# A fifth quarter of room for the states of a selective scan, and C's rows split in place

## The chip, the cores and the metric

The program runs on one core of a Trainium2 chip. The metric is the device time of one execution in microseconds, shown as the median of several runs. A profiled execution of the same program gives the trace from which all rows below are read. The engines are TensorE (PE in the rows, PEld for its weight loads), VectorE (DVE), ScalarE (ACT), GpSimd (POOL) and SyncE (SP), which here only issues DMAs (SPq).

## What is computed

Two transformer-like layers on 4096 tokens of width 256: attention and a mixture of 64 experts, then a selective state-space layer ("mamba") and a small mixture of 8 experts. The change touches the state-space layer alone. Cut to that:

```python
def _L1_attn_ref(x, in_proj_w, conv_w, conv_b, dt_w, dt_b, B_proj_w, C_proj_w, A_log, D_param, out_proj_w):
    ...
    xs = jax.nn.silu(xc).transpose(0, 2, 1)                      # 512 channels
    dt = jax.nn.softplus(jnp.einsum('bld,ed->ble', xs, dt_w) + dt_b)
    Bp = jnp.einsum('bld,nd->bln', xs, B_proj_w)                 # 16 states
    Cp = jnp.einsum('bld,nd->bln', xs, C_proj_w)
    A = -jnp.exp(A_log)

    def step(h, inp):
        dt_t, B_t, x_t, C_t = inp
        a = jnp.exp(dt_t[..., None] * A)
        b = dt_t[..., None] * B_t[:, None, :] * x_t[..., None]
        h = a * h + b
        y_t = jnp.einsum('bdn,bn->bd', h, C_t)
        return (h, y_t)
    ...
    y = ys.transpose(1, 0, 2) + D_param * xs
    y = y * jax.nn.silu(z)
    return jnp.einsum('ble,de->bld', y, out_proj_w)
```

## The kernel before

The whole network is one program of stages, with a barrier between them. The stage in question is `mamba` (tiles named `mb_...`). It holds the 512 channels as four quarters of 128 partitions (`KI` = 4, index m) and walks the 4096 tokens in eight chunks of 512 (`NCH`, `CH`, index c). In each chunk the 16 states (`NS`, index n) are done one after the other; g = 16c + n counts all 128 of them. Every engine has its own program, written out by hand in the order in which it runs; semaphores alone tie the engines together.

For a state g:

- GpSimd makes `gain` (L1924, `make_gain`): dt times x times B, all four quarters in one instruction, in one of two buffers. It waits until the scans of state g-2 have ended. B's row comes by a DMA of SyncE (L1718, `load_b`), whose issue waits for the gain of state g-2.
- ScalarE makes `decay` (L1854, `decays`): exp of dt times A, one quarter at a time, in one of two PSUM buffers. It also keeps the last column of the state (L1859, `keep_last`), once all four scans have ended.
- VectorE runs four scans along the tokens (L1970, `scan`), one a quarter, into the tile `h`, and then multiplies all of `h` by C in one instruction (L1978, `times_c`), into one of two buffers of `ch`.
- TensorE spreads the next state's C over the partitions (L1774, `spread_c`), and adds `ch` to the output in PSUM (L1782, `add`).

`h` has room for exactly one state. So the first scan of state g waits for two things of state g-1: `ch_ready`, which `times_c` counts up when it has ended, and `last_ready` of `keep_last`. The other three scans wait for their `decay` only; `times_c` waits for the last scan through `h_ready`.

Some work is spread over the states of a chunk. VectorE adds the output projection of the chunk before (L1992, `add_out`) between `times_c` of n = 12 and the scans of n = 13, and again between n = 14 and n = 15. Right after the scans of n = 0 it closes the chunk before (L1985, `finish`, four instructions), which waits for TensorE's last `add` of that chunk. TensorE has a further job of eight matmul records at n = 1, 3, 5, 7, 9, and from the second chunk on at 11 and 13.

C reaches TensorE as three bf16 parts. ScalarE copies the product with B's and C's weights into `bc` (L1813, `copy_bc`, at n = 2 for the next chunk). SyncE stores its first 16 rows, B's, to DRAM (L1710, `store_b`, counted by `b_stored`). GpSimd splits it at n = 4 (`split_c`, L1894 to L1904): first part, rest into `bc_rest`, second part, third part, two copies. Behind it at the same n stands a gating step (L1932, `gate`), from the second chunk on one each at n = 2, 3, 4, 5. SyncE's loads of z (L1725) wait for these gates: between `load_b` of n = 5 and of n = 6 stand two of them, for the gates of n = 4 and n = 5.

Of the kernel before, what the change touches and what calls it, by code (L numbers as in the profile page):

```python
# [21 lines left out]
ACT = mybir.ActivationFunctionType  # L22
AX_X = mybir.AxisListType.X

P = 128
# [3 lines left out]
CH = 512  # L29
# [1579 lines left out]
def mamba(nc, w, xs_t, z_dram, x_t):  # L1609
# [10 lines left out]
    with Stage(nc, "mb") as s:  # L1620
# [10 lines left out]
        dtx = s.sb("dtx", [P, 2, KI, CH])  # L1631
        mag = s.sb("mag", [P, 2, CH])
        bc = s.sb("bc", [P, CH])
        bc_rest = s.sb("bc_rest", [BC, CH])
        bc_mid = s.sb("bc_mid", [BC, CH], BF16)
        bc_low = s.sb("bc_low", [BC, CH], BF16)
        c_part = s.sb("c_part", [BC, 2, CH], BF16)
        b_row = s.sb("b_row", [P, RING, CH])
        gain = s.sb("gain", [P, 2, KI, CH])
        h = s.sb("h", [P, KI, CH])  # L1640
        ch = s.sb("ch", [P, 2, KI, CH])
        last = s.sb("last", [P, NS, KI])
        z = s.sb("z", [P, 2, CH])
# [34 lines left out]

        def cols(c):
            return slice(c * CH, (c + 1) * CH)  # L1680

        order = [("bc", 0, 0)]
        for c in range(NCH):
# [17 lines left out]
        with s.block() as block:  # L1701
# [39 lines left out]
            @block.tensor  # L1741
            def _(pe):
                pe.wait_ge(w_loaded, 16 * 8)

                def rate(dst, c, m):
                    for k in range(KI):
                        mm = pe.matmul(dst, w_dt[:, k, m * P:(m + 1) * P], xs_t[:, k, cols(c)],
                                       start=(k == 0), stop=(k == KI - 1))
                    return mm

                def spare_bank(job):
                    kind, c, m = job
                    number = job_number[job]
                    if number >= 1:
                        pe.wait_ge(misc_free, number)
                    if kind == "bc":
                        for k in range(KI):
                            mm = pe.matmul(misc[:], w_bc[:, k, :], xs_t[:, k, cols(c)], start=(k == 0), stop=(k == KI - 1))
                    elif kind == "rate":
                        mm = rate(misc[:], c, m)  # L1760
                    else:
                        pe.wait_ge(gated, (c + 1) * KI)
                        for k in range(KI):
                            mm = pe.matmul(misc[:], w_out[:, k, m * P:(m + 1) * P], xs_t[:, k, cols(c)],
                                           start=(k == 0), stop=(k == KI - 1))
                    mm.then_inc(misc_full, 1)

                def spread_c(g):
                    c, n = divmod(g, NS)
                    if n == 0:  # L1770
                        pe.wait_ge(c_ready, c + 1)
                    if g >= 1:
                        pe.wait_ge(ch_ready, g)
                    pe.matmul(ps_c[:], sel[:, n, :], c_part[:, c % 2, :], start=True, stop=True).then_inc(c_spread, 1)  # L1774

                def add(g):
                    c, n = divmod(g, NS)
                    pe.wait_ge(ch_ready, g + 1)
                    if n == 0 and c >= 1:
                        pe.wait_ge(y_done, c)  # L1780
                    for m in range(KI):
                        mm = pe.matmul(ps_y[:, m, :], ident[:], ch[:, g % 2, m, :], start=(n == 0), stop=(n == NS - 1))  # L1782
                    mm.then_inc(y_added, 1)

                spare_bank(("bc", 0, 0))
                for m in range(KI):
                    rate(ps_y[:, m, :], 0, m).then_inc(first_rate, 1)
                pe.wait_ge(sel_ready, 1)
                spread_c(0)
                for g in range(STATES):  # L1790
                    c, n = divmod(g, NS)
                    if job_at(c, n):
                        spare_bank(job_at(c, n))
                    if g + 1 < STATES:
                        spread_c(g + 1)
                    if g == 0:
                        pe.wait_ge(softplus_step, 4 * KI)
                    add(g)
                for m in range(KD):
                    spare_bank(("out", NCH - 1, m))  # L1800

            @block.scalar
            def _(act):
# [52 lines left out]

                def keep_last(g):
                    act.wait_ge(h_ready, g * KI + KI)
                    act.activation(last[:, g % NS, :], h[:, :, CH - 1], ACT.Copy).then_inc(last_ready, 1)  # L1859

                copy_bc(0)
                for m in range(KI):
# [23 lines left out]
            def _(pool):  # L1886
                def split_c(c):

                    at = c * 5
                    part = c_part[:, c % 2, :]  # L1890
                    pool.wait_ge(bc_copied, c + 1)
                    if c >= 2:
                        pool.wait_ge(c_spread, (c - 1) * NS)
                    pool.tensor_copy(part, bc[0:BC, :]).then_inc(bc_step, 1)  # L1894
                    pool.wait_ge(bc_step, at + 1)
                    pool.tensor_tensor(bc_rest[:], bc[0:BC, :], part, ALU.subtract).then_inc(bc_step, 1)
                    pool.wait_ge(bc_step, at + 2)
                    pool.tensor_copy(bc_mid[:], bc_rest[:]).then_inc(bc_step, 1)
                    pool.wait_ge(bc_step, at + 3)
                    pool.tensor_tensor(bc_low[:], bc_rest[:], bc_mid[:], ALU.subtract).then_inc(bc_step, 1)  # L1900
                    pool.wait_ge(bc_step, at + 4)
                    pool.tensor_copy(c_part[BOTH:2 * BOTH, c % 2, :], bc_mid[BOTH:2 * BOTH, :]).then_inc(bc_step, 1)
                    pool.wait_ge(bc_step, at + 5)
                    pool.tensor_copy(c_part[2 * BOTH:3 * BOTH, c % 2, :], bc_low[2 * BOTH:3 * BOTH, :]).then_inc(c_ready, 1)  # L1904
                    pool.wait_ge(c_ready, c + 1)
# [45 lines left out]
            @block.vector  # L1951
            def _(dve):
                dve.memset(last[:], 0.0).then_inc(zeroed, 1)
                dve.wait_ge(w_loaded, 16 * 8)
                dve.tensor_copy(sel[:], sel_f32).then_inc(sel_ready, 1)
                dve.wait_ge(a_exp, 1)
                dve.tensor_scalar(a_col[:], a_col[:], -1.0, None, ALU.mult).then_inc(a_ready, 1)
                dve.wait_ge(zeroed, 1)
                dve.wait_ge(sel_ready, 1)

                def scan(g):
                    c, n = divmod(g, NS)
                    dve.wait_ge(gain_ready, g + 1)
                    if g >= 1:
                        dve.wait_ge(last_ready, g)
                        dve.wait_ge(ch_ready, g)
                    for m in range(KI):
                        i = g * KI + m
                        dve.wait_ge(decay_ready, i + 1)
                        dve.tensor_tensor_scan(h[:, m, :], decay[:, i % 2, :], gain[:, g % 2, m, :],  # L1970
                                               last[:, n, m:m + 1], ALU.mult, ALU.add).then_inc(h_ready, 1)

                def times_c(g):
                    dve.wait_ge(c_spread, g + 1)
                    dve.wait_ge(h_ready, (g + 1) * KI)
                    if g >= 2:
                        dve.wait_ge(y_added, g - 1)
                    dve.tensor_tensor(ch[:, g % 2], h[:], ps_c[:].unsqueeze(1).to_broadcast([P, KI, CH]),  # L1978
                                      ALU.mult).then_inc(ch_ready, 1)

                def finish(c):
                    dve.wait_ge(y_added, (c + 1) * NS)
                    for m in range(KI):
                        x_c = xs_t[:, m, cols(c)]
                        st = dve.scalar_tensor_tensor(out=x_c, in0=x_c, scalar=skip[:, m:m + 1], in1=ps_y[:, m, :],  # L1985
                                                      op0=ALU.mult, op1=ALU.add)
                    st.then_inc(y_done, 1)

                def add_out(c, m):
                    dve.wait_ge(misc_full, job_number["out", c, m] + 1)  # L1990
                    x_c = x_t[:, m, cols(c)]
                    dve.tensor_tensor(x_c, x_c, misc[:], ALU.add).then_inc(misc_free, 1)  # L1992

                for g in range(STATES):
                    c, n = divmod(g, NS)
                    scan(g)
                    if n == 0 and c >= 1:
                        finish(c - 1)
                    times_c(g)
                    job = job_at(c, n - 1)  # L2000
                    if job and job[0] == "out":
                        add_out(job[1], job[2])
                finish(NCH - 1)
                for m in range(KD):
                    add_out(NCH - 1, m)
# [460 lines left out]
```

## Time and profile before

| | us |
|---|---|
| median of 3 runs | 4368.28 |
| lowest and highest of them | 4365.59, 4369.07 |
| the profiled execution | 4370.27 |
| its span, first to last instruction | 4368.5 |
| first scan of the state-space stage | 3142.0 |
| last `times_c` of it | 4117.2, took 2.29 |

The span is what the rows' times count from: a time such as 3523.84 is microseconds after the first instruction. The two stamps of the stage bound the stretch in which VectorE works through the 128 states. In the timeline of one engine, instructions of the same line that follow each other are one row with their count; the brackets give the engine's idle time ahead of the row and what ended it. A row's end is its start plus its length, and where the next row starts before that end the two overlapped.

### The profile page before, as it was taken

How to read it: one execution, taken by the hardware profiler on the slowest of the kernel's cores; microseconds unless marked ns; L12 is line 12 of the kernel's file. 1: busy time of each engine (PE TensorE's matmuls, PEld its weight loads, DVE VectorE, ACT ScalarE, POOL GpSimd, SP SyncE). 2: the span in 40 equal slices, each digit the busy share in tenths (PEclk: the TensorE clock that was granted, in tenths of full speed). 3: DMA queues.
4: the chain of work that ended last, by engine and by line, in shares of the span. 5: the costliest groups of instructions: out<-in, count | busy, mean ns of one | idle time of the engine just before them, and what ended most of it. 6: DMA issues, size and time to landing. Idle time of an engine off the chain costs nothing. (4 is left out here: it accounts for less than half of the span.)

```text
span 4368.5 us, 61372 instructions
## 1 busy us (share of the span) xinstructions
PE 3790.6 (87%) x19899; PEld 1921.3 (44%) x19906; DVE 2985.5 (68%) x3917; ACT 2359.4 (54%) x4824; POOL 2263.8 (52%) x2624
## 2 busy tenths in 40 slices
PE   8699999999999999962999999968677877777699
PEld 2333333333333333311988888843223333332266
DVE  4568788788878878832443333337499999999743
ACT  3477777777777777750443333326444444444243
POOL 2434544544413212305777777778377777777400
PEclk8899999999999999985999999979889989898899
DMA  5632232221222121212999999975211111111000
GB/s 181 193 95 70 74 81 54 83 70 48 57 68 58 38 72 51 52 31 84 340 332 326 326 323 324 301 251 204 68 40 41 46 45 44 44 44 44 26 29 25
DMA packets 239649, 511.41 MB, mean 117 GB/s; under 512 B 48525, under 2 KB 118051, under 8 KB 233100
## 3 DMA queue, kind: packets, MB, share of 16 engines
q1 hardware_dynamic: 195676, 422.92, 30.7%
q0 software_dynamic: 39056, 76.24, 5.8%
q10 hardware_dynamic: 4608, 8.39, 0.5%
q8 instruction: 162, 2.65, 0.3%
q14 instruction: 147, 1.20, 0.1%
HBM read 411.17 MB, written 104.60 MB: 118 GB/s over the span
## 5 line engine op out<-in xcount | busy, mean ns | idle before, releaser
L764 DVE TENSOR_REDUCE attn_part_max<-attn_score_q 128x2 f32<-128x1024 f32 (+1 forms) x1152 | 1297.7, 1161 | 306.2 <-PE attn_score_q L1007 203.7
L906 ACT ACTIVATE attn_prob<-attn_score 128x512 f32<-128x512 f32 (+3 forms) x2304 | 1158.2, 565 | 392.2 <-PE attn_score L1045 388.0
L1045 PE MATMUL attn_score<-attn_q_rows,attn_k_rows 99*128 99x512 bf16 (+3 forms) x2304 | 744.8, 364 | 4.1 <-ACT attn_prob L906 4.1
L1924 POOL TENSOR_TENSOR mb_gain<-mb_dtx,mb_b_row 128x2048 f32<-128x2048 f32 x128 | 579.0, 4526 | 248.8 <-DVE mb_h L1970 219.4
L1970 DVE TENSOR_TENSOR_SCAN mb_h<-mb_decay,mb_last,mb_gain 128x512 f32<-128x512 f32 x512 | 615.3, 1264 | 56.3 <-POOL mb_gain L1924 34.4
L1063 PE MATMUL attn_acc<-attn_prob,attn_v_all 128*32 128x512 f32 (+3 forms) x4608 | 624.2, 569 | 6.7 <-DVE attn_part_max L764 4.1
L1854 ACT ACTIVATE mb_decay<-mb_dt,mb_a_col 128x512 f32<-128x512 f32 x512 | 351.8, 687 | 483.0 <-DVE mb_h L1970 482.8
L1782 PE MATMUL mb_ps_y<-mb_ch,mb_ident 128*128 128x512 f32 x1024 | 544.4, 682 | 3.9 <-DVE mb_ch L1978 3.9
L1007 PE MATMUL attn_score_q<-attn_k_rows,attn_q_rows 96*128 96x512 bf16 x1792 | 534.6, 379 | 10.6 <-DVE attn_v_all L755 6.2
L1045 PEld LDWEIGHTS attn_score<-attn_q_rows,attn_k_rows 99*128 99x128 bf16 x2304 | 216.1, 96 | 649.9 <-ACT attn_prob L906 415.6
L1297 PE MATMUL exp_ps_h<-exp_x_k,exp_w_gu 128*128 128x128 f32 x3840 | 483.5, 276 | 0.0
L1297 PEld LDWEIGHTS exp_ps_h<-exp_x_k,exp_w_gu 128*128 128x128 f32 x3840 | 456.6, 193 | 0.1
L1261 DVE TENSOR_TENSOR exp_h_a<-exp_act_a,exp_ps_h 128x128 f32<-128x128 f32 x320 | 92.2, 288 | 453.4 <-ACT exp_act_b L1233 450.6
L659 POOL TENSOR_SCALAR_AFFINE_SELECT attn_prob<-attn_prob 128x128 f32<-128x128 f32 x512 | 131.5, 294 | 500.8 <-ACT attn_prob L906 500.4
L1208 POOL DMA_INDIRECT y_rows<-exp_y,exp_to_row x320 | 325.5, 1017 | 99.5 <-issue 71.8
L1202 POOL DMA_INDIRECT exp_rows<-x_rows,exp_from_row x320 | 309.7, 968 | 105.5 <-issue 87.6
L1782 PEld LDWEIGHTS mb_ps_y<-mb_ch,mb_ident 128*128 128x128 f32 x1024 | 227.7, 222 | 255.2 <-issue 246.1
L1978 DVE TENSOR_TENSOR mb_ch<-mb_h,mb_ps_c 128x2048 f32<-128x2048 f32 x128 | 292.8, 2287 | 11.4 <-issue 0.4
L1232 ACT ACTIVATE exp_act_a<-exp_ps_h 128x128 f32<-128x128 f32 x320 | 88.8, 278 | 389.7 <-PE exp_ps_h L1297 388.6
L730 POOL DMA_INDIRECT slot_meta<-attn_meta,attn_slot x256 | 250.9, 980 | 67.5 <-issue 54.9
L1774 PE MATMUL mb_ps_c<-mb_c_part,mb_sel 96*128 96x512 bf16 x128 | 54.5, 425 | 248.4 <-DVE mb_ch L1978 246.5
L1007 PEld LDWEIGHTS attn_score_q<-attn_k_rows,attn_q_rows 96*128 96x128 bf16 x1792 | 172.8, 98 | 163.9 <-DVE attn_part_max L764 12.0
(274 smaller groups left out, 4924.5 us busy)
## 6 DMA issues: line engine op xcount, KB each, us to landing
exp_w_gu<-in_gate_up SPq DMA_DIRECT2D x320, 512.0 KB
csin_got<-y_rows SPq DMA_DIRECT2D x32, 1024.0 KB
mb_b_row<-b_rows SPq DMA_DIRECT2D x128, 256.0 KB
exp_w_dn<-in_down SPq DMA_DIRECT2D x320, 64.0 KB
num_rows<-attn_acc_sb SPq DMA_DIRECT2D x128, 128.0 KB
attn_half<-num_rows SPq DMA_DIRECT2D x32, 512.0 KB, 4.7
qk_rows<-qkv_part SPq DMA_DIRECT2D x32, 384.0 KB
attn_q_rows<-qk_rows SPq DMA_DIRECT2D x128, 96.0 KB
```

The source lines that it names most:

```text
L764: dve.tensor_reduce(part_max[:, p % PART_RING, 2 * a:2 * a + 2, q:q + 1], score_q[:, item % 2, :, 0:width], AX_X, ALU.max).then_inc(max_ta ...
L906: act.activation(prob[:, s % 2, r, lo:CH], score[:, item % 3, lo:CH], ACT.Exp, scale=DH ** -0.5).then_inc(score_taken, 1)
L1007: mm = pe.matmul(out, lhs, k_rows[0:ROWS, k0:k0 + CH], start=True, stop=True)
L1045: pe.matmul(score[:, item % 3, lo:CH], k_rows[0:ROWS + 3, k0:k0 + P], q_rows[0:ROWS + 3, p % Q_RING, lo:CH], start=True, stop=True).then_i ...
L1063: mm = pe.matmul(acc[32 * r:32 * r + 32, lo:CH], v_all[:, 4 * q + r, c:c + 32], prob[:, s % 2, r, lo:CH], start=(q == 0 and j > 0), stop=( ...
L1202: pool.indirect_dma_start(out=rows[:, t % RING, :], out_offset=None, in_=xn_dram, in_offset=bass.IndirectOffsetOnAxis(from_row[:, t:t + 1], 0)
L1208: pool.indirect_dma_start(out=yt_dram, out_offset=bass.IndirectOffsetOnAxis(to_row[:, t:t + 1], 0), in_=y[:, t % RING, :], in_offset=None, ...
L1297: mm = pe.matmul(ps_h[:, u, m * P:(m + 1) * P], w_gu[:, v, at:at + P], x_k[:, u, k, :], start=(k == 0), stop=(k == KD - 1))
L1782: mm = pe.matmul(ps_y[:, m, :], ident[:], ch[:, g % 2, m, :], start=(n == 0), stop=(n == NS - 1))
L1854: act.activation(decay[:, i % 2, :], dt[:, c % 2, m, :], ACT.Exp, scale=a_col[:, m, n:n + 1]).then_inc(decay_ready, 1)
L1924: pool.tensor_tensor(gain[:, g % 2], dtx[:, c % 2], b_row[:, g % RING, :].unsqueeze(1).to_broadcast([P, KI, CH]), ALU.mult).then_inc(gain_ ...
L1970: dve.tensor_tensor_scan(h[:, m, :], decay[:, i % 2, :], gain[:, g % 2, m, :], last[:, n, m:m + 1], ALU.mult, ALU.add).then_inc(h_ready, 1)
```

## The change

`h` gets a fifth quarter. A state of even g lies in quarters 0 to 3 as before; a state of odd g lies in 1 to 4, with its first scanned quarter (m = 0) in place 4 and m = 1, 2, 3 in places 1, 2, 3. `place(g, m)` tells where within the state's four places a quarter lies, and `last`, `ch` and the matmuls of `add` follow it. So the first scan of a state writes where neither `times_c` nor `keep_last` of the state before reads. It now waits for `ch_ready` and `last_ready` of state g-2; the second scan (m = 1) takes over the wait for state g-1.

The room comes from `bc_rest`, which goes away: the rest of the split is written over `bc` itself. For that the subtraction waits for `b_stored`, since the store reads `bc`.

```diff
-        bc_rest = s.sb("bc_rest", [BC, CH])
...
-        h = s.sb("h", [P, KI, CH])
+
+        h = s.sb("h", [P, KI + 1, CH])
...
+        def place(g, m):
+
+            return (m - g % 2) % KI
+
...
-                        mm = pe.matmul(ps_y[:, m, :], ident[:], ch[:, g % 2, m, :], start=(n == 0), stop=(n == NS - 1))
+                        mm = pe.matmul(ps_y[:, m, :], ident[:], ch[:, g % 2, place(g, m), :], start=(n == 0), stop=(n == NS - 1))
...
-                    act.activation(last[:, g % NS, :], h[:, :, CH - 1], ACT.Copy).then_inc(last_ready, 1)
+                    act.activation(last[:, g % NS, :], h[:, g % 2:g % 2 + KI, CH - 1], ACT.Copy).then_inc(last_ready, 1)
...
-                    pool.tensor_tensor(bc_rest[:], bc[0:BC, :], part, ALU.subtract).then_inc(bc_step, 1)
+                    pool.wait_ge(b_stored, 16 * (c + 1))
+                    pool.tensor_tensor(bc[0:BC, :], bc[0:BC, :], part, ALU.subtract).then_inc(bc_step, 1)
...
-                    if g >= 1:
-                        dve.wait_ge(last_ready, g)
-                        dve.wait_ge(ch_ready, g)
                     for m in range(KI):
                         i = g * KI + m
+
+                        before = g - 1 if m == 0 else g
+                        if m < 2 and before >= 1:
+                            dve.wait_ge(last_ready, before)
+                            dve.wait_ge(ch_ready, before)
                         dve.wait_ge(decay_ready, i + 1)
-                        dve.tensor_tensor_scan(h[:, m, :], decay[:, i % 2, :], gain[:, g % 2, m, :],
-                                               last[:, n, m:m + 1], ALU.mult, ALU.add).then_inc(h_ready, 1)
+                        dve.tensor_tensor_scan(h[:, g % 2 + place(g, m), :], decay[:, i % 2, :], gain[:, g % 2, m, :],
+                                               last[:, n, place(g, m):place(g, m) + 1], ALU.mult, ALU.add).then_inc(h_ready, 1)
...
-                    dve.tensor_tensor(ch[:, g % 2], h[:], ps_c[:].unsqueeze(1).to_broadcast([P, KI, CH]),
+                    dve.tensor_tensor(ch[:, g % 2], h[:, g % 2:g % 2 + KI, :], ps_c[:].unsqueeze(1).to_broadcast([P, KI, CH]),
```

No instruction that does work changes its place on any engine. What moves is where the waits stand. VectorE at the start of the stage, states g = 1 and 2, before the change. Semaphores are reused from stage to stage and stand under the name of their first use: attn_acc_copied and attn_diag_ready are `last_ready` and `ch_ready`, attn_score_ready is `decay_ready`, attn_neg_ready is `gain_ready`, attn_pv_done is `c_spread`, attn_score_taken is `h_ready`, attn_acc_stored0 is `y_added`.

```order
L1978 TENSOR_TENSOR mb_ch<-mb_h,mb_ps_c 128x2048 [waits attn_score_taken,attn_pv_done]
L1970 SCALAR_TENSOR_TENSOR mb_h<-mb_decay,mb_last,mb_gain 128x512 [waits attn_acc_copied,attn_score_ready,attn_diag_ready,attn_neg_ready]
L1970 SCALAR_TENSOR_TENSOR mb_h<-mb_decay,mb_last,mb_gain 128x512 [waits attn_score_ready] x3
L1978 TENSOR_TENSOR mb_ch<-mb_h,mb_ps_c 128x2048 [waits attn_score_taken,attn_pv_done]
L1970 SCALAR_TENSOR_TENSOR mb_h<-mb_decay,mb_last,mb_gain 128x512 [waits attn_acc_copied,attn_score_ready,attn_diag_ready,attn_neg_ready]
```

The same place now (the first row is `times_c` of g = 0):

```order
L1985 TENSOR_TENSOR mb_ch<-mb_h,mb_ps_c 128x2048 [waits attn_score_taken,attn_pv_done]
L1977 SCALAR_TENSOR_TENSOR mb_h<-mb_decay,mb_last,mb_gain 128x512 [waits attn_score_ready,attn_neg_ready]
L1977 SCALAR_TENSOR_TENSOR mb_h<-mb_decay,mb_last,mb_gain 128x512 [waits attn_score_ready,attn_acc_copied,attn_diag_ready]
L1977 SCALAR_TENSOR_TENSOR mb_h<-mb_decay,mb_last,mb_gain 128x512 [waits attn_score_ready] x2
L1985 TENSOR_TENSOR mb_ch<-mb_h,mb_ps_c 128x2048 [waits attn_score_taken,attn_pv_done]
L1977 SCALAR_TENSOR_TENSOR mb_h<-mb_decay,mb_last,mb_gain 128x512 [waits attn_acc_copied,attn_score_ready,attn_diag_ready,attn_neg_ready]
```

From g = 2 on the first scan names four semaphores as before, but for the values of two states back; the second scan has gained two. GpSimd's split of C before (ln1_x_loaded7 is `bc_copied`, ln1_const_ready is `bc_step`):

```order
L1894 CAST mb_c_part<-mb_bc 96x512 [waits ln1_x_loaded7]
L1896 TENSOR_TENSOR mb_bc_rest<-mb_bc,mb_c_part 96x512 [waits ln1_const_ready]
L1898 CAST mb_bc_mid<-mb_bc_rest 96x512 [waits ln1_const_ready]
L1900 TENSOR_TENSOR mb_bc_low<-mb_bc_rest,mb_bc_mid 96x512 [waits ln1_const_ready]
L1902 COPY mb_c_part<-mb_bc_mid 32x512 [waits ln1_const_ready]
```

And now, where ln1_centered is `b_stored`:

```order
L1898 CAST mb_c_part<-mb_bc 96x512 [waits ln1_x_loaded7]
L1901 TENSOR_TENSOR mb_bc<-mb_bc,mb_c_part 96x512 [waits ln1_centered,ln1_const_ready]
L1903 CAST mb_bc_mid<-mb_bc 96x512 [waits ln1_const_ready]
L1905 TENSOR_TENSOR mb_bc_low<-mb_bc,mb_bc_mid 96x512 [waits ln1_const_ready]
L1907 COPY mb_c_part<-mb_bc_mid 32x512 [waits ln1_const_ready]
```

The subtraction is the one instruction of GpSimd with a new wait.

## Rows read from the trace of the kernel before

**Rows 1.** The page, part 1: busy us of each engine, share of span, instructions.

```profile
PE 3790.6 (87%) x19899; PEld 1921.3 (44%) x19906; DVE 2985.5 (68%) x3917; ACT 2359.4 (54%) x4824; POOL 2263.8 (52%) x2624
```

**Rows 2.** Windows, chunk 3: length; busy PE, PEld, DVE, ACT, POOL; TensorE clock; DMA.

```profile
3505.80:3629.00 123.20, 95.76 (x201) 39.80 (x202) 117.22 (x86) 55.80 (x97) 91.91 (x35) 0.90 0.15 43
```

**Rows 3.** Waits of VectorE, 3145 to 4120: total us, times, longest.

```profile
DVE mb_h L1970 <- DVE mb_ch L1978: 21.9, 107, 0.6
DVE mb_h L1970 <- POOL mb_gain L1924: 5.7, 6, 1.3
DVE xs_t L1985 <- PE mb_ps_y L1782: 4.6, 7, 0.7
```

**Rows 4.** Timeline of VectorE, chunk 3, from n = 1: start, length, idle before.

```profile
3521.35 2.29 DVE L1978 TENSOR_TENSOR mb_ch<-mb_h,mb_ps_c 128x2048 f32<-128x2048 f32 x1
3523.84 4.81 DVE L1970 TENSOR_TENSOR_SCAN mb_h<-mb_decay,mb_last,mb_gain 128x512 f32<-128x512 f32 x4 [0.20 <-DVE mb_ch L1978]
3528.74 2.29 DVE L1978 TENSOR_TENSOR mb_ch<-mb_h,mb_ps_c 128x2048 f32<-128x2048 f32 x1
...
3554.51 4.81 DVE L1970 TENSOR_TENSOR_SCAN mb_h<-mb_decay,mb_last,mb_gain 128x512 f32<-128x512 f32 x4 [1.32 <-POOL mb_gain L1924]
```

**Rows 5.** Timeline of VectorE around an `add_out`, n = 12 to 13 of chunk 2.

```profile
3480.57 2.29 DVE L1978 TENSOR_TENSOR mb_ch<-mb_h,mb_ps_c 128x2048 f32<-128x2048 f32 x1
3482.78 0.68 DVE L1992 TENSOR_TENSOR x_t<-x_t,mb_misc 128x512 f32<-128x512 f32 x1
3483.38 4.80 DVE L1970 TENSOR_TENSOR_SCAN mb_h<-mb_decay,mb_last,mb_gain 128x512 f32<-128x512 f32 x4
```

**Rows 6.** Timeline of ScalarE, n = 2 of chunk 3: a decay, then `keep_last`.

```profile
3527.51 0.69 ACT L1854 ACTIVATE mb_decay<-mb_dt,mb_a_col 128x512 f32<-128x512 f32 x1 [0.48 <-DVE mb_h L1970]
3528.68 0.21 ACT L1859 ACTIVATE mb_last<-mb_h 128x4 f32<-128x4 f32 x1 [0.48 <-DVE mb_h L1970]
```

**Rows 7.** Timeline, end of chunk 2: `times_c`, TensorE's last `add`, `finish`; a later `add`.

```profile
3503.35 2.29 DVE L1978 TENSOR_TENSOR mb_ch<-mb_h,mb_ps_c 128x2048 f32<-128x2048 f32 x1
...
3506.00 5.29 PE L1782 MATMUL mb_ps_y<-mb_ch,mb_ident 128*128 128x512 f32 x8
...
3511.33 2.72 DVE L1985 SCALAR_TENSOR_TENSOR xs_t<-xs_t,mb_skip,mb_ps_y 128x512 f32<-128x512 f32 x4 [0.68 <-PE mb_ps_y L1782]
...
3525.27 3.60 PE L1782 MATMUL mb_ps_y<-mb_ch,mb_ident 128*128 128x512 f32 x8
```

**Rows 8.** Timeline of GpSimd, chunk 3, from `make_gain` of n = 4 on.

```profile
3528.79 4.53 POOL L1924 TENSOR_TENSOR mb_gain<-mb_dtx,mb_b_row 128x2048 f32<-128x2048 f32 x1 [1.62 <-DVE mb_h L1970]
...
3533.95 1.15 POOL L1896 TENSOR_TENSOR mb_bc_rest<-mb_bc,mb_c_part 96x512 f32<-96x512 f32 x1
...
3539.64 4.52 POOL L1924 TENSOR_TENSOR mb_gain<-mb_dtx,mb_b_row 128x2048 f32<-128x2048 f32 x1
3544.10 1.29 POOL L1932 TENSOR_TENSOR xs_t<-xs_t,mb_z 128x512 f32<-128x512 f32 x1
3549.93 9.01 POOL L1924 TENSOR_TENSOR mb_gain<-mb_dtx,mb_b_row 128x2048 f32<-128x2048 f32 x2 [4.55 <-DMA mb_b_row<-b_rows]
```

**Rows 9.** Timeline of SyncE's queue, chunk 3: `store_b`, and the `load_b` of n = 6.

```profile
3530.05 0.32 SPq L1710 DMA_DIRECT2D b_rows<-mb_bc  x1
...
3545.78 13.52 SPq L1718 DMA_DIRECT2D mb_b_row<-b_rows  x4
```

**Rows 10.** Timelines of SyncE's queue and of GpSimd at the stage's start.

```profile
3118.84 0.33 SPq L1710 DMA_DIRECT2D b_rows<-mb_bc  x1
3120.43 0.81 SPq L1718 DMA_DIRECT2D mb_b_row<-b_rows  x2
...
3119.57 1.15 POOL L1896 TENSOR_TENSOR mb_bc_rest<-mb_bc,mb_c_part 96x512 f32<-96x512 f32 x1
...
3124.39 1.26 POOL L1911 TENSOR_TENSOR mb_dt<-mb_dt,mb_mag 128x512 f32<-128x512 f32 x1 [0.43 <-ACTq L1844]
3125.73 1.28 POOL L1915 TENSOR_TENSOR mb_dtx<-mb_dt,xs_t 128x512 f32<-128x512 f32 x1
```

More of the change, by code:

```diff
@@ L1895, in split_c @@
                     pool.wait_ge(bc_step, at + 1)
-                    pool.tensor_tensor(bc_rest[:], bc[0:BC, :], part, ALU.subtract).then_inc(bc_step, 1)
+                    pool.wait_ge(b_stored, 16 * (c + 1))
+                    pool.tensor_tensor(bc[0:BC, :], bc[0:BC, :], part, ALU.subtract).then_inc(bc_step, 1)
                     pool.wait_ge(bc_step, at + 2)
-                    pool.tensor_copy(bc_mid[:], bc_rest[:]).then_inc(bc_step, 1)
+                    pool.tensor_copy(bc_mid[:], bc[0:BC, :]).then_inc(bc_step, 1)
                     pool.wait_ge(bc_step, at + 3)
-                    pool.tensor_tensor(bc_low[:], bc_rest[:], bc_mid[:], ALU.subtract).then_inc(bc_step, 1)
+                    pool.tensor_tensor(bc_low[:], bc[0:BC, :], bc_mid[:], ALU.subtract).then_inc(bc_step, 1)
                     pool.wait_ge(bc_step, at + 4)
```

## The prediction

> **What bounds the kernel now.** I began with the busy times of the whole span, where no engine is the bound throughout: VectorE is busy for 68% of it [rows 1]. The change touches only the state-space stage, so I read that alone, by windows of one chunk. In chunk 3 VectorE is busy for 117.22 of 123.20 us, TensorE for 95.76, GpSimd for 91.91, ScalarE for 55.80 [rows 2]. VectorE is the bound there, with 6 us of idle in a chunk. What that idle time is stands in the table of its waits: 21.9 us in 107 places between `times_c` and the first scan of the next state, 5.7 us in 6 places for GpSimd's `gain`, 4.6 us in 7 places for TensorE's last `add` before `finish` [rows 3]. VectorE never waits for the spread of C, for `decay` or for `keep_last`; they are not in the table.
>
> One state in the timeline: `times_c` starts at 3521.35 and takes 2.29, so it ends at 3523.64; the first scan starts at 3523.84, 0.20 later; the four scans take 4.81 together, and `times_c` follows 0.09 after them [rows 4]. A state is 7.39 us (3528.74 less 3521.35). From the start of `times_c` to the start of the next scan it is 2.49 us. None of the other waits of that scan ends last. Its decay was finished at 3528.20, before `times_c` began at 3528.74, and `keep_last` at 3528.89, while `times_c` had 2.1 us to go [rows 4, 6]. So it is `times_c` itself that the scan waits for.
>
> **What the first scan's wait is worth.** The change takes this wait from the first scan, which then has only waits that were over long before. The trace has the same engine going from `times_c` to an instruction that needn't wait: `add_out` starts at 3482.78, 2.21 after `times_c` began at 3480.57, that is 0.08 before its end [rows 5]. From `add_out` to a first scan, whose four waits have been satisfied by then, the overlap is 0.08 too: `add_out` ends at 3483.46, the scan starts at 3483.38 [rows 5]. So I put the next scan 0.08 before the end of `times_c` in place of 0.20 after it: 2.49 less 2.21 is 0.28 us a state. The other bound is 0.20, if only the gap closes.
>
> For this the trace speaks and a rule speaks against. The Trainium skill, "VectorE: DVE Perf Modes", section "The DRAIN you can't avoid", says that eight copies with a semaphore after each took as long as with one after the last, and its table advises to spare instructions rather than semaphores. By that rule the sum would be 0 and the time would stay at 4368.3. Rows 4 and 5 disagree with it here: 2.49 us with the wait, 2.21 without, on the same `times_c`. The eight copies may have had no wait on the semaphore; no row here shows that.
>
> **How many states give it.** There are 127 steps from one state to the next.
> - In 14 of them (n = 12 to 13 and n = 14 to 15, chunks 1 to 7) `add_out` lies between, so the wait is covered already [rows 5]. Nothing to gain.
> - In 24 (the four steps from n = 2 to n = 6, chunks 1 to 6) VectorE ends up waiting for a chain that doesn't get shorter. It begins at the end of the scans of n = 2: `make_gain` of n = 4 at 3528.79, the split of C, a gate, `make_gain` of n = 5 at 3539.64, the gate that ends at 3545.39, the load of z, the load of B for n = 6 at 3545.78, which arrives at 3549.93, and `make_gain` of n = 6, 4.5 us [rows 8, 9]. The scan of n = 6 starts at 3554.51 after 1.32 us of waiting, 5.7 us in all six [rows 3, 4]. If VectorE comes earlier there, it waits longer: nothing to gain.
> - In 7 (n = 15 to n = 0) the saving is lost at `finish`. `times_c` of n = 15 ends at 3505.64, TensorE's last `add` takes from 3506.00 to 3511.29, and `finish` starts at 3511.33 after 0.68 us of waiting [rows 7]. That chain hangs on the end of `times_c`; scans that start 0.28 earlier only add to the 0.68.
>
> 127 - 14 - 24 - 7 = 82 steps, and 82 x 0.28 = 23.0 us. The check: 107 waits in the table, less 7, less the 18 of the first three steps of each late chain (the fourth is booked on GpSimd), is 82 too [rows 3].
>
> **What is added and moved.** The waits for state g-1 now stand before the second scan. They are two more conditions on 127 instructions, and both have been met for about 1 us when the second scan could start: `times_c` ended about when the first scan began, and `keep_last` 2 us before [rows 4, 6]. Queued behind them are only this state's scans. The nearest row is the first scan behind `add_out`: it has four satisfied waits and still starts 0.08 before the end of the instruction ahead of it [rows 5]. By it the two waits cost 0. The other bound is the 0.28 that the first scan pays now. I take 0. The scans, `times_c`, `keep_last` and the matmuls have the same number and shapes as before; only addresses differ, and I cost them at nothing.
>
> The split waits for the store. At the stage's start the store is issued at 3118.84, and the load that waits for it goes out at 3120.43: 1.59 us [rows 10]. In chunk 3 it is issued at 3530.05, and the subtraction starts at 3533.95, 3.90 later [rows 8, 9]. Both hang on the end of the scans of n = 2, so they keep this distance. The wait is over before it is reached and costs nothing; if the store took as long as the load of B (3545.78 to 3549.93, 4.15 us), it would be 0.25 in each of six late chains, 1.5 us. Only in the first split does it bind: 3120.43 less 3119.57 is 0.86 us. GpSimd waits for ScalarE right behind that split, 0.43 us and again before its next `dt` [rows 10], and these absorb it. Writing in place costs GpSimd nothing: `dt` in place takes 1.26 and `dtx`, which isn't, 1.28 [rows 10].
>
> **Sum.** Span 4368.5 - 23.0 = 4345.5, and with the 1.8 us around it an execution of 4347.3 under the profiler. That execution lay 2.0 above the median, so against the median of 4368.28 I predict 4345.3.
>
> **Rivals.**
> - Only the gap closes, and the first scan does not overlap the end of `times_c`: 82 x 0.20 = 16.4, so 4351.9. For it: no row shows a scan right behind a `times_c` without a wait. Against it: the two pairs of rows 5 without an unmet wait both overlap.
> - More is won, because the late chains shrink too or TensorE keeps its upper clock at the chunk's end. There `add` takes 5.29, at another place 3.60 [rows 7]; eight records in 3.60 are its pace at the higher level of 2.4 GHz, and 5.29 includes the lower of 1.2 GHz. With idle stretches 0.28 shorter it may fall less often. At most all 113 steps without `add_out` give 0.28: 31.6, so 4336.7.
> - The wait on the engine's own result costs nothing that can be had back (the rule above), or the first scan is held by something that ends at the same moment: 4368.3. Rows 5 speak against it.
> - The second scan pays what the first one saves. If its two new waits keep it from overlapping, it starts as a scan behind a wait does, 0.28 later, in the 96 steps outside the late chains and `finish` (127 - 31): 26.9 - 23.0 = 3.9, so 4372.2. It turns slower from 0.24 us for each.
> - TensorE becomes the bound, slower: with VectorE's period down to 7.11 two states are 14.2 us. TensorE has two adds and a job in them, 3 x 3.60 at the higher level and 3 x 5.29 = 15.9 where its clock falls in between [rows 7], plus two spreads. If one pair a chunk fell behind by that 1.7 us and more, the loss stays small; if all seven pairs did, it is 49 x (15.9 + 0.8 - 14.2) = 122, less 23.0: 4467. The 0.8 are two spreads of 0.4, the start of `add` less the end of `times_c` [rows 7]. It decides from a mean `add` of 4.5 us. Against it: VectorE doesn't once wait for the spread of C [rows 3], and more work per us hardly lowers a clock that fell after idling.
>
> **Chances.** The forecast (19 to 27 us won) 0.70; only the gap 0.09; more is won 0.07; nothing 0.05; the second scan pays 0.05; TensorE 0.04. A measurement of this kernel can tell about 0.2%, 8.7 us, from no change. Faster by more: 0.70 + 0.09 + 0.07 = 0.86; within it: 0.10; slower: 0.04. The range leaves out the last three cases, 0.14: from 4337, all steps, to 4354, which is the gap alone (4351.9) and 2 us for the spread of the three runs.
>
> **What the profile would show.** The row of `times_c` as VectorE's own wait, 21.9 us in 107 places, is gone or nearly. `times_c` to the next scan is 2.21 and a state 7.11. GpSimd's six waits grow from 5.7 by 6 x 3 x 0.28 to about 10.7; the seven before `finish` from 4.6 by 7 x 0.28 to about 6.6. From the first scan to the end of the last `times_c`, 977.4 us, becomes 954.4. The four scans still take 4.81 together; if that grew, the second scan pays. I am wrong if a new row of the second scan appears, if the spread of C appears among VectorE's waits, or if the subtraction waits for the store in the later chunks.

## The result, and the profile after

The changed kernel takes 4336.29 us (median of 4 runs, 4333.36 to 4337.77), the kernel before 4366.93 beside it: a ratio of 0.9931, 95% interval 0.9916 to 0.9945, or 30 us less (24 to 37). I had forecast 23.0 us less and a range down to 4337; the time lies 0.7 us under it. Later comparisons put the kernel before at medians between 4363.0 and 4367.7.

Waits of VectorE in the changed kernel, 3145 to 4089 (total us, times, longest):

```profile
DVE mb_h L1977 <- POOL mb_gain L1929: 12.2, 6, 2.8
DVE xs_t L1992 <- PE mb_ps_y L1786: 1.9, 2, 1.0
DVE mb_ch L1985 <- issue: 1.3, 3, 0.4
```

Against [rows 3]: the row of `times_c`, 21.9 us in 107 places, is gone. GpSimd's six waits grew from 5.7 to 12.2. The waits at `finish` fell from seven to two, where I had expected all seven to grow.

Timeline of VectorE, chunk 3, from `times_c` of n = 1 (start, length, idle before):

```profile
3510.17 2.29 DVE L1985 TENSOR_TENSOR mb_ch<-mb_h,mb_ps_c 128x2048 f32<-128x2048 f32 x1
3512.38 4.80 DVE L1977 TENSOR_TENSOR_SCAN mb_h<-mb_decay,mb_last,mb_gain 128x512 f32<-128x512 f32 x4
3517.27 2.29 DVE L1985 TENSOR_TENSOR mb_ch<-mb_h,mb_ps_c 128x2048 f32<-128x2048 f32 x1
...
3538.56 2.29 DVE L1985 TENSOR_TENSOR mb_ch<-mb_h,mb_ps_c 128x2048 f32<-128x2048 f32 x1
3542.80 2.46 DVE L1977 TENSOR_TENSOR_SCAN mb_h<-mb_decay,mb_last,mb_gain 128x512 f32<-128x512 f32 x2 [1.95 <-POOL mb_gain L1929]
```

The step of [rows 4] from `times_c` to the next scan, 2.49 us, is 2.21 (3512.38 less 3510.17), and a state takes 7.10 in place of 7.39. The scans behind it still take 4.80, so the second scan's new waits cost nothing. At n = 6 VectorE waits 1.95, longer than the 1.32 of [rows 4], as expected: the chain there did not get shorter.

The end of chunk 2 is the place I got wrong. TensorE's last two adds and VectorE around `finish`, from two timelines:

```profile
3488.59 6.45 PE L1786 MATMUL mb_ps_y<-mb_ch,mb_ident 128*128 128x512 f32 x8
3495.98 0.38 PE L1778 MATMUL mb_ps_c<-mb_c_part,mb_sel 96*128 96x512 bf16 x1 [0.93 <-DVE mb_ch L1985]
3496.19 3.60 PE L1786 MATMUL mb_ps_y<-mb_ch,mb_ident 128*128 128x512 f32 x8
...
3495.75 4.80 DVE L1977 TENSOR_TENSOR_SCAN mb_h<-mb_decay,mb_last,mb_gain 128x512 f32<-128x512 f32 x4
3500.47 2.70 DVE L1992 SCALAR_TENSOR_TENSOR xs_t<-xs_t,mb_skip,mb_ps_y 128x512 f32<-128x512 f32 x4
```

In [rows 7] the last add of the chunk took 5.29 us, and `finish` waited 0.68 for it. Here it takes 3.60, ends at 3499.79, and `finish` follows the scans with an overlap and no wait. That holds for five of the seven chunks. In chunks 0 and 1 the last add still took 5.29 and 5.11, and `finish` waited 0.97 and 0.96.

GpSimd's first split and chunk 3's, with the store of B (two timelines of GpSimd, one of SyncE's queue):

```profile
3119.09 1.15 POOL L1901 TENSOR_TENSOR mb_bc<-mb_bc,mb_c_part 96x512 f32<-96x512 f32 x1 [1.07 <-DMA b_rows<-mb_bc]
...
3522.49 1.15 POOL L1901 TENSOR_TENSOR mb_bc<-mb_bc,mb_c_part 96x512 f32<-96x512 f32 x1
...
3518.59 0.32 SPq L1714 DMA_DIRECT2D b_rows<-mb_bc  x1
```

The subtraction waits for the store only in the first split, as expected; in chunk 3 the store goes out 3.90 us ahead of it.

The stage, from the first scan to the end of the last `times_c`, went from 977.45 us to 950.00: 27.45 less. The table sorts it by the steps of my sum, from the starts of the scans in both traces. The end of a chunk has two steps, n = 15 to 0 and n = 0 to 1, and the forecast had one of them give nothing. Here the first of them is counted as plain, and the one that contains `finish` stands by itself.

| steps | number | forecast, us won | measured |
|---|---|---|---|
| plain | 82 | 23.0 | 23.3 |
| last add of a chunk, `finish` | 7 | 0 | 5.3 |
| late chain, n = 2 to 6 | 24 | 0 | -1.25 |
| with `add_out` between | 14 | 0 | 0.1 |

The plain steps contain 0.7 us of new stalls. Three times in place of once `times_c` starts 0.44 us behind the scans in place of 0.09, and VectorE waits for nobody meanwhile (1.3 and 0.4 us of "issue"). The kernel of e2 below, which has the same added waits and none of the gain, also has 1.3. Without these stalls a plain step gave 0.29 us. What is left of the 34.8 us between the two spans lies outside the stage: the first scan starts 1.5 us sooner, and what follows the last `times_c` takes 243.2 us in place of 249.0. I don't count that for the change: the same tail took 243.2, 243.1 and 241.9 in e1, e4 and e6, which have the old scans, and 248.9 in e10, which has the new ones.

### The profile page after: what moved, and what is told of

Same layout as the page of the kernel before. It is cut to its first block and busy times, and to the rows that moved or that the text cites. A ratio compares the mean times of both kernels' runs of the same rounds, so it can differ in the third digit from the quotient of the medians.

```text
span 4333.7 us, 61506 instructions
## 1 busy us (share of the span) xinstructions
PE 3774.0 (87%) x19899; PEld 1916.9 (44%) x19906; DVE 2975.7 (69%) x3917; ACT 2358.6 (54%) x4824; POOL 2261.4 (52%) x2624
```

## The experiments

"The stage" is the length just defined. Each kernel has one profile, and the same late chain differs by up to 1.3 us from profile to profile, so 1 to 2 us of stage are not read as an effect.

**e1: the split in place alone.** On the kernel before:

```diff
-        bc_rest = s.sb("bc_rest", [BC, CH])
...
+                    pool.wait_ge(b_stored, 16 * (c + 1))
-                    pool.tensor_tensor(bc_rest[:], bc[0:BC, :], part, ALU.subtract).then_inc(bc_step, 1)
+                    pool.tensor_tensor(bc[0:BC, :], bc[0:BC, :], part, ALU.subtract).then_inc(bc_step, 1)
...
```

> The kernel before with the split written in place and its wait for the store, and nothing else of the change; h keeps four quarters. Measured by the stage, from the start of the first scan to the end of the last times_c: 977.5 us before, 950.0 with the whole change. Theory (the split costs and gives nothing): stage 977.5 within 1.5, the six waits for gain 5.7 within 1.5, time 4367 within 4. Rival (the split is part of the gain, by addresses or by a shorter chain of GpSimd): stage below 975. Rival (the wait for the store binds in the late chains): the six waits above 8 us.

Measured: stage 977.4, the six waits 6.4 us, 4363.38 us against 4362.96, ratio 1.0005 (0.9995 to 1.0014). The split gives and costs nothing.

**e2 and e3: which of the two waits.** On the changed kernel, the first scan waits for `times_c` of the state before (e2), or for `keep_last` of it (e3):

```diff
                         if m < 2 and before >= 1:
                             dve.wait_ge(last_ready, before)
-                            dve.wait_ge(ch_ready, before)
+                        if m < 2 and g >= 1:
+                            dve.wait_ge(ch_ready, g)
```

```diff
-                        if m < 2 and before >= 1:
-                            dve.wait_ge(last_ready, before)
+                        if m < 2 and g >= 1:
+                            dve.wait_ge(last_ready, g)
+                        if m < 2 and before >= 1:
                             dve.wait_ge(ch_ready, before)
```

> The changed kernel, but the first scan waits again for times_c of the state before (its wait for keep_last stays two states back). Theory (the 0.28 us a step is the wait for times_c): the row of times_c among VectorE's waits is back with about 21.9 us in 107 places, times_c to scan is 2.49 us, the stage 977 within 2, the time 4367 within 5. Rival (the room or the addresses give the gain, and a wait for an engine's own result costs nothing, as the Trainium skill, VectorE: DVE Perf Modes, section The DRAIN you can't avoid, would have it): stage about 950, time about 4336.

> The changed kernel, but the first scan waits again for keep_last of the state before (its wait for times_c stays two states back). Theory (keep_last ends 2 us before times_c and costs nothing): as the changed kernel, times_c to scan 2.21 us, stage 950 within 3, time 4336 within 5. Rival (ScalarE's copy is what the scan waited for): stage 977, time 4367.

Measured: e2 has a stage of 978.1 and 4365.78 us, ratio 1.0002 (0.9992 to 1.0011), with the wait back, as the waits of its VectorE show:

```profile
DVE mb_h L1978 <- DVE mb_ch L1986: 22.1, 106, 0.6
```

e3 has a stage of 949.4 and 4336.52 us, ratio 0.9939 (0.9922 to 0.9956). So the whole gain, the part at `finish` too, comes with the one wait for `times_c`. The fifth quarter by itself, the addresses and `keep_last` have no part in it.

**e4: idle matmuls ahead of the last adds.** They multiply a tile of zeros and add the product to the output sum. On the kernel before (the tile and its semaphore are left out here):

```diff
...
+                    if n >= 14:
+                        for k in range(2):
+                            pe.matmul(ps_y[:, k, :], zero[:], xs_t[:, k, cols(c)], start=False, stop=False)
                     if g + 1 < STATES:
                         spread_c(g + 1)
```

> The kernel before, with two idle matmuls of TensorE (a stationary tile of zeros, added to the output sum, so that nothing changes) ahead of the spread of C at n = 14 and at n = 15 of each chunk. Theory (finish waits because TensorE's last add of a chunk runs partly at 1.2 GHz after idling, 5.1 to 5.3 us in place of 3.60): the last adds take 3.60, the seven waits before finish fall from 4.6 us to under 1, and each of the seven chunks is 0.76 shorter (the wait of 0.68 and an overlap of 0.08): 5.3 us, stage 972.1, time 4361.6 within 4. Rival (finish waits for the length of TensorE's queue whatever its clock): the waits stay at 4.6 or grow by the filler's 1.8 us each, the stage 977.5 or longer.

Measured: stage 977.4, 4365.8 us, ratio 1.0003 (0.9994 to 1.0013). The expectation failed: all seven last adds stayed slow. Timeline of TensorE at the end of a chunk:

```profile
3503.18 3.60 PE L1784 MATMUL mb_ps_y<-mb_ch,mb_ident 128*128 128x512 f32 x8
3506.62 1.88 PE L1799 MATMUL mb_ps_y<-xs_t,mb_zero 128*128 128x512 f32 x4
3510.74 0.38 PE L1776 MATMUL mb_ps_c<-mb_c_part,mb_sel 96*128 96x512 bf16 x1 [2.24 <-DVE mb_ch L1985]
3510.95 5.29 PE L1784 MATMUL mb_ps_y<-mb_ch,mb_ident 128*128 128x512 f32 x8
```

The filler (L1799) runs, but TensorE still idles 2.24 us behind it, and the add that follows takes 5.29. The filler had moved the slow piece off the add of n = 14 (3.60 in place of 5.29), not off the last one.

**e7 and e8: more and less work ahead of the last adds of the changed kernel.** e7 is the filler of e4 on the changed kernel; e8 moves a job:

```diff
-                 11: ("out", -1, 0), 13: ("out", -1, 1)}
+                 11: ("out", -1, 0), 12: ("out", -1, 1)}
```

> The changed kernel with the idle matmuls of TensorE at n = 14 and n = 15. In the changed kernel's trace finish waits 0.97 in two chunks and not at all in five. Theory (TensorE's clock decides): no wait before finish in any of the seven, stage 950.0 - 2 x 1.05 = 947.9, time 4334 within 4. Rival (the five were luck of addresses or of something else than the clock): two or more waits of 0.9 stay.

> The changed kernel, but TensorE's second output job of a chunk stands at n = 12 in place of 13, and with it VectorE's second add_out behind times_c of n = 13 in place of 14. TensorE then has no job in n = 13, 14 and 15 and idles three times in a row before the chunk's end. Theory (TensorE's clock decides what finish gives): the last add takes 5.1 to 5.4 us in all seven chunks, the seven waits before finish are 0.97 each, 6.8 us, the stage 950.0 + 5 x 1.05 = 955.3, the time 4341.5 within 4. Rival (not the clock): finish keeps its waits at 1.9 us in two chunks, stage 950.

Measured: e7 has one wait of 0.96 left, where none was expected, and a stage of 949.05 against 947.9 (4339.19 us, 0.9940, 0.9923 to 0.9957). e8 went against the expectation: the last add takes 3.60 in six of seven chunks, and the stage is 949.6 (4339.09 us, 0.9936, 0.9919 to 0.9953). Timeline of TensorE in e8 at the end of chunk 2:

```profile
3494.45 0.39 PE L1778 MATMUL mb_ps_c<-mb_c_part,mb_sel 96*128 96x512 bf16 x1 [3.79 <-DVE mb_ch L1985]
3494.68 5.29 PE L1786 MATMUL mb_ps_y<-mb_ch,mb_ident 128*128 128x512 f32 x8
3501.64 0.38 PE L1778 MATMUL mb_ps_c<-mb_c_part,mb_sel 96*128 96x512 bf16 x1 [1.67 <-DVE mb_ch L1985]
3501.86 3.60 PE L1786 MATMUL mb_ps_y<-mb_ch,mb_ident 128*128 128x512 f32 x8
```

The long idle stretch is followed by a slow add, over which the granted clock is 0.68. Over the last one it is 1.00, which is 2.4 GHz. More idle time earlier in the chunk doesn't make the last add slow.

**e11: four idle matmuls in place of two** in e4's kernel, so that hardly any idle time is left.

> The kernel before, with four idle matmuls in place of two at n = 14 and at n = 15, 3.6 us each time at the higher level, so that TensorE idles under 1.5 us ahead of its last add of a chunk. With two of them the last adds still took 5.25 to 5.29 us behind an idle stretch of 2.5. Theory A (idle time shortly ahead of the last add decides whether it runs at 1.2 GHz): the last adds take 3.60, the waits at finish are gone, stage 977.4 - 7 x 0.76 + up to 7 x 0.1 = about 972. Theory B (where in the chunk the clock's dips fall decides, and they come from the idle stretches of n = 11 and n = 13): some of the seven stay at 5.1 to 5.3 and wait 0.68 or more, stage 974 to 979.

Measured: stage 973.6, 4363.19 us, ratio 0.9989 (0.9980 to 0.9998). Timeline of TensorE, then of VectorE, at the end of chunk 2:

```profile
3503.14 3.60 PE L1799 MATMUL mb_ps_y<-xs_t,mb_zero 128*128 128x512 f32 x8
3507.27 0.38 PE L1776 MATMUL mb_ps_c<-mb_c_part,mb_sel 96*128 96x512 bf16 x1 [0.53 <-DVE mb_ch L1985]
3507.48 3.60 PE L1784 MATMUL mb_ps_y<-mb_ch,mb_ident 128*128 128x512 f32 x8
...
3512.05 2.70 DVE L1992 SCALAR_TENSOR_TENSOR xs_t<-xs_t,mb_skip,mb_ps_y 128x512 f32<-128x512 f32 x4
```

All seven last adds take 3.60, and `finish` waits nowhere, with the scans of the kernel before. Theory A expected this. It shows that with next to no idle time the last add is fast, not what decides where there is some. The stage is 1.6 above its 972; the late chain of chunk 1 alone had a wait of 2.13 in place of 1.01.

**e9: `finish` behind `times_c`.** On the kernel before:

```diff
-                    if n == 0 and c >= 1:
-                        finish(c - 1)
                     times_c(g)
+                    if n == 0 and c >= 1:
+                        finish(c - 1)
```

> The kernel before, with finish behind times_c of n = 0 in place of ahead of it. TensorE's last add of the chunk then has 2.4 us more before VectorE asks for it, whatever its clock. Theory (in the kernel before the 7 waits at finish, 4.6 us, stood between the changed kernel and the part of its gain that I had not forecast; they hang on TensorE's last add alone): the waits are gone, the step from n = 0 to n = 1 goes from 10.61 to 9.75 us (4.81 + 0.09 + 2.29 - 0.08 + 2.72 - 0.08), the stage 977.4 - 7 x 0.86 = 971.4. Rival (finish waits for something else that moves along): waits of 0.6 stay, stage 975 or more.

Measured: no wait at `finish`, the step 9.74, stage 972.4 with one late chain that waits 1.73 (971.4 expected); 4363.4 us, ratio 0.9990 (0.9981 to 0.9999). Five of the seven last adds were still slow (4.92 to 5.98), so `finish` had waited for the last add and for nothing else.

**e5 and e6: the late chain.** The two loads of z move behind the load of B for n = 8, on the changed kernel (e5) and on the one before (e6):

```diff
-                        if n == 5:
+                        if n == 8:
                             load_z(c, 0)
                             load_z(c, 1)
```

> The changed kernel, but the two loads of z that stand between the loads of B for n = 5 and n = 6 are issued behind the one for n = 8. Theory (24 steps gave nothing since VectorE ran into a chain through the gates, the load of z and the load of B): the load of B for n = 6 goes out some 4 us sooner or more, the six waits for gain (12.2 us) fall to under 1, the stage is 12.2 + 6 x 0.08 = 12.7 shorter: 937.3, the time 4323.6 within 4. Rival (GpSimd's own work, two gains, split and gates, holds VectorE there whatever the loads): the waits stay above 6 us, the stage above 944.

> The kernel before with the same move of the two loads of z. Theory: the six waits for gain (5.7 us) turn into the ordinary 0.20 behind times_c: 5.7 - 1.2 = 4.5 us, stage 973.0, time 4362.4 within 4. Together with the run of the changed kernel with this move it gives the change without the late chains: (127 - 14) steps less those at finish, 35.7 us, against 27.5 with them. Rival (the loads don't matter): stage 977.5.

Measured: e5 has no wait for `gain` after the first state, a stage of 939.05, and 4329.88 us (ratio 0.9919, 0.9902 to 0.9936). Waits of its VectorE, 3147 to 4081:

```profile
DVE xs_t L1992 <- PE mb_ps_y L1786: 3.7, 4, 1.0
DVE mb_ch L1985 <- issue: 1.3, 3, 0.4
```

The stage is 1.7 above the 937.3 expected, and the first row says why: four waits at `finish` in place of two. The time is 6.3 above its 4323.6; that one was counted from 4336.29, measured in another comparison. GpSimd's own work doesn't hold VectorE. Timeline of GpSimd at n = 5 and 6 of chunk 3, a gate between the two gains:

```profile
3525.84 4.52 POOL L1929 TENSOR_TENSOR mb_gain<-mb_dtx,mb_b_row 128x2048 f32<-128x2048 f32 x1
3530.32 1.27 POOL L1937 TENSOR_TENSOR xs_t<-xs_t,mb_z 128x512 f32<-128x512 f32 x1
3531.55 4.50 POOL L1929 TENSOR_TENSOR mb_gain<-mb_dtx,mb_b_row 128x2048 f32<-128x2048 f32 x1
```

The gain of n = 6 starts right behind the gate; in [rows 8] it waited 4.55 us for B's row. e6 has a stage of 973.05 (973.0 expected), 4366.03 us, ratio 1.0000 (0.9990 to 1.0009). The change is worth 34.0 us of stage between e6 and e5 (35.7 expected), against 27.45 with the chain in place. The 24 late steps give 7.0 of it, 0.29 each.

**e10: both moves on the changed kernel.**

> The changed kernel, with both moves: the two loads of z behind the load of B for n = 8, and finish behind times_c of n = 0. Theory: nothing holds VectorE from the first scan to the last times_c, so the stage is 113 plain steps: 106 of 7.10, 14 of 7.69 behind add_out, 7 of 9.75, and the last state's 7.19: 752.6 + 107.7 + 68.3 + 7.2 = 935.7 with one or two stalls of 0.35 for instruction fetches, about 936.5. Against the changed kernel 13.5 us less, time about 4324. Rival (what is lifted in one place comes back in another): stage above 940.

Measured: stage 936.53, 4328.7 us, ratio 0.9906 (0.9890 to 0.9921). VectorE's waits from the second scan on are one row:

```profile
DVE mb_ch L1985 <- issue: 1.3, 3, 0.4
```

It is 13.5 us of stage below the changed kernel, as expected. In total time that is 7.6 by the medians, which were taken beside different runs of the kernel before, and 4.7 above the 4324 expected. By time e5 and e10 can't be told apart. Their medians lie below that of the changed kernel (4336.29), but the intervals of their ratios overlap with its 0.9916 to 0.9945, so that they beat it is shown by the stage and not by the time.

## Why the prediction was wrong

- **The wait and its size were right.** 0.28 a step: 2.49 became 2.21. e2 brings the 22.1 us back and with them the whole time, e3 doesn't. The Trainium skill, "VectorE: DVE Perf Modes", section "The DRAIN you can't avoid", states for its copies that a semaphore behind each costs nothing extra. It doesn't say whether they waited for it. To a wait on the result of the instruction just ahead that rule can't be carried over: here it cost 0.28 us each, 23.3 us in the 82 plain steps.
- **The 82 steps were right**: 23.3 us against 23.0. So were the 14 with `add_out`.
- **The second scan's new waits cost nothing**, as taken: the four scans take 4.80. What I hadn't counted are the two further stalls of 0.35 us that come with them, 0.7 us.
- **The 24 steps of the late chain gave nothing**, as forecast. The 1.25 us lost beyond that, mostly in one chain (chunk 2, a wait of 2.77 us), are no more than what these steps differ by among the kernels that have the old scans and the old loads (181.6 to 183.2 us). e5 shows that it was this chain, and the load of B behind the loads of z within it.
- **The step that failed is the third term of the count: that in 7 steps "the saving is lost at `finish`".** I took the last add's 5.29 us for a fixed length and reasoned that scans starting sooner only add to the wait. In five of seven chunks the add took 3.60 instead, and the chunk got 1.08 us shorter (10.61 to 9.53): the 0.28 of the step, the wait of 0.68 and an overlap of 0.08, with rounding. That is 5.3 us, and it makes most of the miss within the stage: 27.45 measured, 23.0 forecast. The granted clock bears out that it is the clock: over the last add of chunk 2 it is 0.68 before and 1.00 after. I had named it among the rivals ("TensorE keeps its upper clock at the chunk's end"), given it 0.07, and priced it at 0.28 a step at most, although [rows 7] had the 0.68 and the 0.08 to add. From that price came the lower end of the range. With the 5.3 beside the 23.0, 4340 would have been the forecast.
- **The rest of the miss.** The time lies 9.0 us under the forecast of 4345.3: 4.45 are the stage's, and 1.35 come from the kernel before, which I had taken at 4368.28 and which measured 4366.93. The remaining 3.2, from 27.45 to the 30.64 between the two medians, can't be assigned. The interval of the ratio alone spans 13 us, and in the eleven experiments what the medians give differs from what the stage gives by 2.9 us less to 0.8 more. That the time fell outside the range, by 0.7 us, is within the 4.4 us by which its four runs differ.

What is shown about `finish`: in the traces with `finish` ahead of `times_c` every wait goes with a last add of 4.9 to 6.0 us, and every add of 3.60 with none; taking away nearly all idle time makes all seven fast (e11); and giving the add more time removes the wait (e9). In all thirteen traces the granted clock over a last add of 3.60 is 1.00, and over the slow ones 0.60 to 0.73.

What is not settled is why the shorter step makes the last add fast more often. Without filler it was fast in 3 of 28 chunks of the four kernels with the 7.39 us step (before, e1, e2, e6), and in 19 of 28 of those with the 7.10 us step (after, e3, e5, e8). With `finish` moved it was 2 of 7 (e9) against 3 of 7 (e10), hardly a difference. The idle stretches shortly ahead don't tell fast from slow. Timeline of TensorE in e3, which has the same waits for `times_c` as the changed kernel, at the ends of chunks 2 and 3:

```profile
3491.03 5.29 PE L1786 MATMUL mb_ps_y<-mb_ch,mb_ident 128*128 128x512 f32 x8
3498.59 0.38 PE L1778 MATMUL mb_ps_c<-mb_c_part,mb_sel 96*128 96x512 bf16 x1 [2.26 <-DVE mb_ch L1986]
3498.80 3.60 PE L1786 MATMUL mb_ps_y<-mb_ch,mb_ident 128*128 128x512 f32 x8
...
3610.18 5.29 PE L1786 MATMUL mb_ps_y<-mb_ch,mb_ident 128*128 128x512 f32 x8
3617.74 0.59 PE L1778 MATMUL mb_ps_c<-mb_c_part,mb_sel 96*128 96x512 bf16 x1 [2.26 <-DVE mb_ch L1986]
3618.12 5.11 PE L1786 MATMUL mb_ps_y<-mb_ch,mb_ident 128*128 128x512 f32 x8
```

The add of n = 14 and the idle time behind it are the same, and the last add is fast in one chunk and slow in the other (there the spread ahead of it is slower too, 0.59 against 0.38). Where in the chunk the slow pieces fall moved with the step; I had no way to foresee that from the rows, only to price both outcomes.

## What to carry to other kernels

A wait on the result of the instruction just ahead costs an engine that is the bound the gap and the overlap, 0.28 us here, and a little room so that the next one needs only older results takes all of it away. Count, then, at how many places something else is waiting right behind: a chain through a DMA queue took 24 of 127 steps here, and moving two loads in that queue gave them back. Where the next wait is for TensorE, look whether the same matmuls take different times in the trace, here 3.60 and 5.29 us; price the step by both before calling it lost.

## What the hardware showed that I had not expected

The same eight matmul records took 3.60 us or 5.29 us at the same place of a chunk, and the idle time right ahead of them does not tell which. Behind 2.24 or 2.25 us of idling and a filler it was 5.25 to 5.29 in six chunks of e4 and 3.60 in four chunks of e7. Behind 2.26 us of idling and an add of 5.29 it was 3.60 in three chunks of e3 and 5.11 in a fourth. With 0.53 us of idling and less they took 3.60 in all seven chunks (e11).

And VectorE's "issue" stalls of 0.35 us went from one to three with 252 added waits: one in each of the six kernels without them, three in each of the seven with them. In the traces of the kernel before, the changed one and e1 to e3, each of these stalls is followed, 0.67 to 0.70 us after the start of the stalled `times_c`, by a transfer of 8 KB on the queue of instructions (q14 in the profile). That ties the stalls to the loading of instructions; no run shows more of how.
